# Early item products in groups of three behind three blocks, in place of pairs behind four

**Profiler page.** The page is one execution under the profiler, slowest core; times in us unless marked ns, Lnnn a source line. Parts: engine busy times, 40 slices in busy tenths (PEclk is TensorE's granted clock), DMA queues, the critical chain, the costliest instruction groups (busy, mean ns, idle before and its releaser), DMA issues.

```text
span 393.3 us, 5795 instructions; the slowest of 8 cores (391.1 to 393.3 us)
## 1 busy us (share of the span) xinstructions
PE 377.7 (96%) x1737; PEld 271.6 (69%) x1737; DVE 276.8 (70%) x1048; ACT 242.5 (62%) x692; POOL 61.0 (16%) x82
## 2 busy tenths in 40 slices
PE   7999999999999999999999999999999999999970
PEld 4988887688875888884888857886886894333330
DVE  2388887787897598898589894898689887322233
ACT  2277878567784678777487774778586674022232
POOL 4056123223221232300000001000000000331000
PEclk9899999999999999999999999999999999999995
DMA  7993955445568455574536528192522799999918
GB/s 185 320 337 111 320 216 213 143 182 213 215 197 282 165 213 213 137 297 164 222 102 247 202 92 284 65 330 99 227 102 105 261 315 318 334 332 329 350 29 326
DMA packets 18128, 86.45 MB, mean 220 GB/s; under 512 B 4752, under 2 KB 5680, under 8 KB 9008
## 3 DMA queue, kind: packets, MB, share of 16 engines
q1 hardware_dynamic: 15504, 81.19, 58.3%
q0 software_dynamic: 1584, 3.23, 2.9%
q10 hardware_dynamic: 1008, 1.66, 1.4%
HBM read 81.26 MB, written 4.81 MB: 219 GB/s over the span
## 4 chain that ended last, share of the span: by engine, by line
PE 95%; DMA 2%; DVE 1%; ACT 0%; issue 0%; DVEq 0%
PE k_ps L879 68%; PE logit_ps L938 21%; PE k_ps L903 2%; DMA ue_raw<-ue_l 2%; PE score_ps L921 1%; DVE logits L853 1%; PE score_ps L949 0%; PE logit_ps L949 0%; ACT logits L630 0%; PE logit_ps L958 0%; DVEq L99 0%; PE score_ps L992 0%; ACT chunk_factor L634 0%; DVE row_rec L849 0%; DVE factor_times_sum L846 0%
## 5 line engine op out<-in xcount | busy, mean ns | idle before, releaser
L563 ACT ACTIVATE k_ps<-k_ps,q_t 128x200 f32<-128x200 f32 (+20 forms) x348 | 100.7, 353 | 30.0 <-PE k_ps L879 29.7
L702 DVE SCALAR_TENSOR_TENSOR weighted<-k_ps,cat_ve,weighted 128x512 f32<-128x512 f32 (+3 forms) x78 | 56.8, 728 | 52.1 <-ACT weighted L573 39.1
L938 PE MATMUL logit_ps<-items,cat_ve 128*64 128x512 f32 (+1 forms) x416 | 85.6, 568 | 0.0
L718 DVE CUSTOM_DVE_ANT_0 x<-x,attn 128x200 f32<-128x200 f32 (+16 forms) x336 | 82.0, 307 | 0.0
L879 PE MATMUL k_ps<-x_hi_other,ue_hi 128*128 128x512 f32 (+2 forms) x196 | 75.7, 386 | 0.0
L879 PE MATMUL k_ps<-x_lo_other,ue_hi 128*128 128x512 f32 (+2 forms) x196 | 75.4, 385 | 0.0
L879 PE MATMUL k_ps<-x_hi_other,ue_lo 128*128 128x512 f32 (+2 forms) x196 | 75.4, 385 | 0.0
L879 PE MATMUL k_ps<-x_hi_now,ue_hi 128*128 128x512 f32 x192 | 75.4, 393 | 0.0
L879 PE MATMUL k_ps<-x_lo_now,ue_hi 128*128 128x512 f32 x192 | 74.8, 390 | 0.0
L879 PE MATMUL k_ps<-x_hi_now,ue_lo 128*128 128x512 f32 x192 | 74.8, 390 | 0.0
L938 PEld LDWEIGHTS logit_ps<-items,cat_ve 128*64 128x64 f32 x416 | 28.4, 137 | 53.1 <-issue 52.6
(11 more groups left out here) (121 smaller groups left out, 397.7 us busy)
## 6 DMA issues: line engine op xcount, KB each, us to landing
items<-items_l SPq DMA_DIRECT2D x48, 1024.0 KB, 10.0
x<-x_l SPq DMA_DIRECT2D x22, 1024.0 KB, 6.3
probs_out<-logits SPq DMA_DIRECT2D x7, 256.0 KB, 4.1
mask_bias<-logits POOLq DMA_DIRECT2D x1, 1562.5 KB, 11.7
mask_now<-mask_bias POOLq DMA_DIRECT2D x12, 128.0 KB, 6.4
we_raw<-we_l SPq DMA_DIRECT2D x4, 256.0 KB, 9.1
x<-x_second_l SPq DMA_DIRECT2D x2, 512.0 KB, 10.4
items<-items_end SPq DMA_DIRECT2D x4, 212.0 KB, 23.8
```

The lines of the kernel that those rows point to most:

```text
L563: made = nc.scalar.activation(th[:, m, cols], th[:, m, cols], ACT.Tanh, bias=q_t[:, m, row:row + 1])
L702: nc.vector.scalar_tensor_tensor(w, th[:, m, cols], ve[:, m:m + 1], w, ALU.mult, ALU.add).then_inc(weighted_made, 1)
L718: made = nc.vector.tensor_tensor_reduce(xs, xs, attn_of(t)[:, cols], 1.0, 0.0, ALU.mult, ALU.add, pooled)
L938: made = nc.tensor.matmul(logit_ps[side * B:(side + 1) * B, bank, 0:w], cat[:, half * KT + k], items[slot][:, k, side, 0:w], start=(opens ...
```

**Old kernel.**

| | before |
|---|---|
| time, median of 3 | 394.01 us |
| time of the profiled execution | 395.14 us |
| span of its slowest core | 393.3 us |
| PE busy | 377.7 us (96%) |
| DVE busy | 276.8 us (70%) |
| ACT busy | 242.5 us (62%) |
| POOL busy | 61.0 us (16%) |
| key matmuls (L879), share of the chain that ended last | 68% |
| item products (L938), share of the chain | 21% |

**Computes.**

```python
q = last_memory @ We.T
k = jnp.einsum('bsh,ih->bsi', all_memory, Ue)
score = jnp.einsum('bsh,h->bs', jnp.tanh(q[:, None, :] + k), Ve[0])
attn = jax.nn.softmax(score, axis=1)
ctx = jnp.einsum('bs,bsh->bh', attn, all_memory)
cat = jnp.concatenate([ctx, last_memory], axis=1)
logits = cat @ item_matrix_transpose
logits = logits.at[rows, mask].set(-1000000000.0)
return jax.nn.softmax(logits, axis=1)
```

**Change tried.** The list that places the 11 early products is changed; nothing else. Products 0, 1, 2 now stand behind block 5, products 3, 4, 5 behind block 11, products 6, 7, 8 behind block 17, product 9 behind block 22 and product 10 behind the last block. Before, they stood in pairs behind blocks 4, 8, 13 and 17, and singly behind 20, 22 and the last. VectorE's takes move with them, and so do the places of the item loads in SyncE's queue.

```diff
-    step_of = [4, 4, 8, 8, 13, 13, 17, 17, 20, 22, STEPS - 1]
+    step_of = [5, 5, 5, 11, 11, 11, 17, 17, 17, 22, STEPS - 1]
     early_after = {t: [n for n in range(EARLY) if step_of[n] == t] for t in step_of}
     assert len(step_of) == EARLY
```

**Forecast.** TensorE was taken to bound the kernel; 394.0 us plus about 11 for waits before third products, less 0.5 for fewer switches, gave 404.5 us, 8 times in 10 between 400.5 and 408.5.

**After the run.** Change in run time: +3.8%.

The changed kernel is slower: 1.0375 times the time of the kernel before, 95% interval 1.0354 to 1.0396, which is 14.8 us on 394.01 us. Some executions of every kernel here were disturbed (one die at a lower clock) and are left out; of the last two kernels among the experiments one execution each is left, so that their times have no interval.

A forecast was written before the change was run, and what follows sets the result against it.

The forecast's parts named there:

- TensorE bounds the blocks, nothing downstream takes a wait up: Whole span: TensorE waits only four times, 1.9 us the longest, never in the blocks; added waits lie on its path.
- Three gaps of together 10.2 us, up to 14: Before each group's third product, TensorE waits for VectorE's first copy: 4.2 us behind block 5, 3.0 behind 11 and 17.
- the longer without products, the later: VectorE's first copy starts 8.1 to 9.3 us after a group begins, more the longer VectorE and ScalarE lacked products.
- Two fewer switches give back 0.5 us: On TensorE, two fewer switches between keys and products give back some 0.5 us, by estimate.
- The third masked chunk behind block 17 makes VectorE wait; slack holds it: Behind block 17, the third masked chunk makes VectorE wait for a mask load; its slack should hold that.
- If the copy starts only 8.1 us late everywhere, 401.3 us: Strongest way to not slower by 2%: gaps of 4.2, 1.8 and 1.8 us; within 2% had chance 0.20.

The follow-up runs named there:

- the last two kernels among the experiments: Sooner-take kernel with product 5 moved from block 11 to 13: 394.47 us; changed kernel, takes unchanged, with that same move: 403.0 us.

**Why the prediction was wrong.**

The forecast was 404.5 us, in a range of 400.5 to 408.5; the kernel took 1.0375 times 394.01 us, or 408.8. The direction and the first cause were right, the size was not.

**The main cause of the outcome** is that three products in a row have only the two banks of `logit_ps`. TensorE must wait before the third until VectorE has copied the first, which stands late in VectorE's program, and after this idle time it mostly runs at half clock (granted clock 0.50). Per core that is 9.35 us of waits and 5.6 us of slower products, together 15.0 us; the mean span grew by 14.0 us (392.3 to 406.3), as the keys took 0.4 us less and the start and end of the program 0.8 us less. With the copy moved some 3.6 us forward, and nothing moved among the products, they fell from 100.9 to 86.3 us, against 85.8 before the change.

**"TensorE bounds the blocks, nothing downstream takes a wait up."** Right. The waits show in full: keys and scores took 274.77 us after and 275.15 before.

**"Three gaps of together 10.2 us, up to 14", of which the sum took 11.** Right in mechanism, a little high: 4.2, 2.8 and 2.4 us, 9.35 in all. Behind block 5 the forecast was exact. Behind 11 and 17 I took the copy's start from the latest case, 9.3 us, since six blocks without products were to leave VectorE later still; it came 9.1 us after the group's start behind block 11 in the mean and 8.7 behind 17. The 9.3 was one core's: behind block 13 of the kernel before, five blocks after the last products, the eight cores lie between 8.2 and 9.5 us. So "the longer without products, the later" is not borne out by six blocks and 8.7 us. The 1.65 us too many hid part of the miss below; that was luck.

**"Two fewer switches give back 0.5 us."** Right: 0.4 us.

**The step that failed** is that the sum ended with the waits: what the idle time does to the matmuls behind it was put at nothing, without a reason. The third product of each group, left at the full clock's 3.5 us, took up to 6.7 us, because the granted clock was 0.50 after the wait. The missing term is 5.6 us; with it the same sum gives 394.0 + 9.35 + 5.6 - 0.4 = 408.6 us. With the waits filled by unused matmuls the third product behind block 5 came right after the same copy, at clock 1.00, and took 3.65 us, with the DMA share at 1.00. The trace before had a hint, which I did not read: TensorE waited 1.9 us for a load at its start, and soon behind that the granted clock was 0.50 from 9.0 to 12.4 us (four matmuls of the first keys in 1.0, then 1.4 and 1.6 us). The Trainium skill, "TensorE: Matmul & The Clock Gate", section "Part 1: The HAM clock gate", says that the array's default is a throttled clock, 1.2 GHz in place of 2.4, and that activity releases the throttle. The trace agrees: 0.50 after the gap of 4.4 us, 1.00 again from the next block on.

**"The third masked chunk behind block 17 makes VectorE wait; slack holds it."** Right for that chunk: VectorE stood 6.0 to 9.4 us ahead of its take, at first for the product itself and last for the mask, and blocks 18 to 22, less their products, took 55.86 us after and 56.1 us before. Missed was the first masked chunk (product 5), moved from block 13 to block 11, to where the scatter of the mask (25 small DMAs in a row that write it to memory) has not ended on every core: GpSimd issued the first mask load between 140 and 173 us. In the changed kernel it costs one core 1.2 us. It became the larger price once the waits were gone: with the sooner copy alone the kernel was still 3.2% slower, VectorE of its slowest core standing 17.6 us at that mask; with this chunk put back behind block 13 as well it took 394.5 us (one execution).

**"If the copy starts only 8.1 us late everywhere, 401.3 us."** Not borne out, and for the same reason as the forecast: the waits came near it (9.35 against 7.8 us), and the clock's 5.6 us stood in neither sum.

**What to carry to other kernels.**

Work that is put into a row on the bounding engine is limited by the buffers its results go to: count the banks, then look in the program of the engine that empties them for where the copy stands, not for how long it takes. Price an idle stretch of TensorE as the wait plus what the matmuls behind it lose at the lower clock; here that was 5.6 us on 9.35, 60% on top. And before a group is moved forward, check what each of its members needs on every core, as here the core whose mask came last could set the time.

**What the runs showed of the hardware.**

The waits ahead of a third product in the changed kernel, in the kernel before with product 8 alone moved to block 17, and in the changed kernel with product 5 moved to block 13: after 15 waits of 1.84 to 1.90 us the granted clock was 1.00 over the product every time; of 17 waits of 2.28 to 3.63 us, 15 were followed by a product at a lower clock; and all 16 of 4.1 to 4.5 us were. That is no safe limit: the 1.9 us wait at the start of the kernel before was followed by 0.50. And the same wait can go either way. Two cores of the changed kernel behind block 11, first core 5, then core 0 (start:end, length, busy time of PE, PEld, DVE, ACT and POOL, then granted clock, DMA share, GB/s):

```profile
166.10:168.40 2.30, 0.12 (x2) 0.00 (x0) 2.27 (x4) 0.24 (x1) 0.61 (x1) 1.00 0.73 278
168.40:172.00 3.60, 3.51 (x16) 1.06 (x16) 0.63 (x2) 0.00 (x0) 0.00 (x0) 1.00 0.99 303
```

```profile
163.10:165.50 2.40, 0.09 (x2) 0.00 (x0) 2.37 (x4) 0.26 (x1) 0.00 (x0) 1.00 0.99 416
165.50:169.00 3.50, 3.49 (x10) 1.07 (x12) 0.55 (x1) 0.00 (x0) 0.00 (x0) 0.61 1.00 424
```

Both waited 2.3 us by the timeline; one went on at 1.00, the other at 0.61, which cost it 1.7 us. What decides between them stays open here.

The scatter of the mask (25 indirect DMAs in a row) varies widely too: its end, seen by the first mask load behind it, lies between 144 and 175 us on the eight cores of the kernel before and between 140 and 173 us after, for the same instructions; with product 8 alone moved to block 17 one core saw it at 185 us.
